# A scan stage with its 192-row outputs as 128 rows plus two half-width 64-row parts, and two decay buffers instead of three

## The diff under test

The 192 features of the graph, mamba and gate outputs are laid out as 128 rows by 512 tokens, plus the last 64 features of the first sequence in rows 0 to 63 and of the second in rows 64 to 127, by 256 tokens. One tile is thus 128 x 768 in place of 96 x 1024, and the second part is made by two matmuls of 64 columns each, for half of the tokens each. The weights are loaded in this arrangement. All decays lie in the two PSUM buffers. At the last step of each 8, TensorE sums the states ahead of its other work of that step. The last three products of the graph convolution move from the next block's steps 0 and 1 to steps 21 to 23. The output product has its bias as a matmul of its own; VectorE takes it up between scan and product of step 18, after step 17 before, and the second norm's small parts follow a step later. In the last block, fusing and second norm's end run on VectorE. In the first block the norm of the next block and the order of DMA stores are moved.

```diff
-SPARE = (5, 8, 13, 16)
-GCN_AT = {16: 4, 17: 1, 18: 4, 19: 2, 21: 2, 22: 3, 23: 3}
-GCN_TAIL = 19
+GCN_AT = {16: 4, 17: 1, 18: 4, 19: 2, 21: 3, 22: 4, 23: 4}
...
 def decay_home(k):
-    return 4 if k in SPARE else 2 * (sum(n not in SPARE for n in range(k)) % 2)
+    return 2 * (k % 2)
...
-        xg = carve(KP, KT, BT)
-        xmb = carve(KP + 1, KT, BT)
+        xg = carve(P, BT + SEQ)
+        xmb = carve(P, BT + SEQ)
...
# gcn (TensorE)
-                last = nc.tensor.matmul(ps[0:KP, 7, :], wconv[0:rows, r, m * KP:(m + 1) * KP],
-                                        xnT[j][0:rows, k, :, tap:tap + SEQ], start=(r == 0), stop=(r == CPROD - 1))
+                if m == 0:
+                    last = nc.tensor.matmul(ps[:, 7, :], wconv[0:rows, r, 0:P], xnT[j][0:rows, k, :, tap:tap + SEQ],
+                                            **flags)
+                else:
+                    for h in range(SPB):
+                        last = nc.tensor.matmul(ps[LOW * h:LOW * (h + 1), 7, 0:SEQ], wconv[0:rows, r, P:D],
+                                                xnT[j][0:rows, k, h, tap:tap + SEQ], **flags)
...
# gate_pe
-            ops = [(w, x[0:KP], k) for w, x in ((wgg, xg), (wgm, xmb)) for k in range(KT)]
-            for n, (w, x, k) in enumerate(ops):
-                last = nc.tensor.matmul(ps[0:KP, 7, :], w[:, k, m * KP:(m + 1) * KP], x[:, k, :],
-                                        start=(n == 0), stop=(n == 3))
+            if m == 0:
+
+                for h, (w, x) in enumerate(ops):
+                    if h == 1:
+                        last.then_inc(gt_rows.sem, 1)
+                        pe.wait_ge(gt_rows.sem, gt_rows.at(i))
+                    nc.tensor.matmul(ps[:, 7, :], w[:, 0, 0:P], x[:, part(0)], start=(h == 0), stop=False)
+                    for n, (w, x) in enumerate(ops):
+                        last = nc.tensor.matmul(ps[:, 7, cols(h)], w[half(h), 1, 0:P], x[half(h), part(1)],
+                                                start=False, stop=(h == 1 and n == 1))
+            else:
+                for n, (w, x) in enumerate(ops):
+                    for h in range(SPB):
+                        nc.tensor.matmul(ps[half(h), 7, 0:SEQ], w[:, 0, P:D], x[:, cols(h)], start=(n == 0), stop=False)
+                    for h in range(SPB):
+                        last = nc.tensor.matmul(ps[half(h), 7, 0:SEQ], w[half(h), 1, P:D], x[half(h), part(1)],
+                                                start=False, stop=(n == 1))
...
# out_pe
-                for k in range(KT):
-                    last = nc.tensor.matmul(tile_in(5, t), xmb[0:KP + k, k, t * P:(t + 1) * P], wout[0:KP + k, k, :],
-                                            start=(k == 0), stop=(k == KT - 1))
+                nc.tensor.matmul(tile_in(5, t), ones[:, :], b1row[:, :], start=True, stop=False)
+                nc.tensor.matmul(tile_in(5, t), xmb[:, t * P:(t + 1) * P], wout[:, 0, :], start=False, stop=False)
+                last = nc.tensor.matmul(tile_in(5, t), xmb[rows, at:at + P], wout[rows, 1, :], start=False, stop=True)
...
# body_pe
+                last_of_tile = k % (2 * GROUPS) == 2 * GROUPS - 1
+                if last_of_tile:
+                    state_sum(pe, i, k)
...
-                    if k == 0:
-                        gcn(pe, i - 1, 1 - j, GCN_TAIL, GCN_TAIL + 1)
-                    if k == 1:
-                        gcn(pe, i - 1, 1 - j, GCN_TAIL + 1, 2 * CPROD)
...
-                state_sum(pe, i, k)
+                if not last_of_tile:
+                    state_sum(pe, i, k)
...
# body_act
-                    if ahead not in SPARE:
-                        decay(act, i, ahead)
-                    if ahead + 1 in SPARE:
-                        decay(act, i, ahead + 1)
+                    decay(act, i, ahead)
...
# body_dve
+                if back and k == 18:
+                    out_dve(dve, i - 1, front)
                 if k not in ON_POOL:
                     product_dve(dve, i, j, k)
...
-                    if k == 17:
-                        out_dve(dve, i - 1, front)
```

More of the change, by code:

```diff
@@ L96, in decay_before @@
     return n
-assert (STEPS - len(SPARE)) % 2 == 0 and set(SPARE) <= set(ON_POOL)
 def nth(steps, name):
@@ L179, in build @@
         wmo = sb("wmo", [P, DT3, D])
-        wgg = sb("wgg", [KP, KT, D])
-        wgm = sb("wgm", [KP, KT, D])
-        wout = sb("wout", [KP + 1, KT, D])
+        wgg = sb("wgg", [P, KT, D])
+        wgm = sb("wgm", [P, KT, D])
+        wout = sb("wout", [P, KT, D])
         fold = sb("fold", [P, 32])
@@ L185, in build @@
         n1w, n1b = vc[:, 38:40], vc[:, 40:42]
-        gcb, cvb = vc[0:KP, 4:6], vc[0:KP, 6:8]
-        ggb, gmb = vc[0:KP, 8:10], vc[0:KP, 10:12]
+        gcb, cvb = vc[:, 4:6], vc[:, 6:8]
+        ggb, gmb = vc[:, 8:10], vc[:, 10:12]
         cw = vc[:, 12:24].rearrange("p (a b) -> p a b", b=CTAPS)
         cb, dskip = vc[:, 24:27], vc[:, 30:33]
-        xgb, gateb = vc[0:KP, 34:36], vc[0:KP, 36:38]
+        xgb, gateb = vc[:, 34:36], vc[:, 36:38]
         nega = sb("nega", [P, 2 * QS * GROUPS])
@@ L345, in build @@
         wgcn = flat(hb[0])[:, 0:2 * D].rearrange("p (k f) -> p k f", k=2)
-        gate = xnC.rearrange("p t f -> p (t f)")[0:KP, :].rearrange("p (k t) -> p k t", k=KT)
+        gate = xnC.rearrange("p t f -> p (t f)")[:, 0:BT + SEQ]
+        part = lambda m: (slice(0, BT), slice(BT, BT + SEQ))[m]
         o = xnC.rearrange("p t f -> p (t f)")[:, 0:TPB * D].rearrange("p (t f) -> p t f", t=TPB)
@@ L408, in build @@
         mo_kept = event("mamba_out_kept", KT)
+        gt_rows = event("gate_low_rows_summed")
         gt_ready = event("gate_ready", KT)
@@ L639, in _ @@
             sp.dma_start(vc[:, 38:42], d["norm1"]).then_inc(s_wc, 16)
-            for dst, name in ((wconv, "wconv"), (wxp, "wxp"), (wmo, "wmo"), (wgg, "wgg"), (wgm, "wgm")):
+            for dst, name in ((wconv, "wconv"), (wxp, "wxp"), (wmo, "wmo")):
                 sp.dma_start(dst[:, :, :], d[name]).then_inc(s_wc, 16)
-            sp.dma_start(wout[0:KP, :, :], d["wout"]).then_inc(s_wc, 16)
-            sp.dma_start(wout[KP:KP + 1, 1, :], d["outb"].rearrange("(o f) -> o f", o=1)).then_inc(s_wc, 16)
+            for dst, name in ((wgg, "wgg"), (wgm, "wgm"), (wout, "wout")):
+                sp.dma_start(dst[0:KP, 0, :], d[name][:, 0, :]).then_inc(s_wc, 16)
+                sp.dma_start(dst[KP:P, 0, :], d[name][0:P - KP, 1, :]).then_inc(s_wc, 16)
+                for h in range(2):
+                    sp.dma_start(dst[LOW * h:LOW * (h + 1), 1, :], d[name][P - KP:KP, 1, :]).then_inc(s_wc, 16)
             sp.dma_start(wdt[0:RANK, :], d["wdt"]).then_inc(s_wc, 16)
@@ L649, in _ @@
             sp.dma_start(fold[:, :], d["pick"][0:32, :].unsqueeze(1).broadcast_to([32, 4, 32])).then_inc(s_wc, 16)
-            sp.dma_start(vc[0:KP, 4:12], d["vc_fm"]).then_inc(s_wc, 16)
+            for rows, c, src in ((slice(0, KP), 4, d["vc_fm"][:, 0::2]), (slice(KP, P), 4, d["vc_fm"][0:P - KP, 1::2]),
+                                 (slice(0, LOW), 5, d["vc_fm"][P - KP:KP, 1::2]),
+                                 (slice(LOW, P), 5, d["vc_fm"][P - KP:KP, 1::2])):
+                sp.dma_start(vc[rows, c:12:2], src, allow_slow_non_contiguous=True).then_inc(s_wc, 16)
             sp.dma_start(vc[:, 12:33], d["vc_ch"]).then_inc(s_wc, 16)
@@ L664, in _ @@
             sp.sem_inc(s_alone, 1)
-            sp.wait_ge(s_wc, 16 * 44)
+            sp.wait_ge(s_wc, 16 * 55)
             sp.sem_inc(s_alone, 1)
@@ L671, in _ @@
                 sp.dma_start(dst, d[name].partition_broadcast(P)).then_inc(s_wc2, 16)
+            sp.dma_start(b1row[:, :], d["outb"].rearrange("(o f) -> o f", o=1)).then_inc(s_wc2, 16)
             spread_bc(sp, 0, 0)
-            body_sp(sp, 0, 0)
+            for f in range(DT3):
+                store(sp, 0, f)
+                if f < 2:
+                    spread(sp, 0, f)
+            for q in range(2, QS):
+                spread(sp, 0, q)
+            spread_bc(sp, 1, 1)
             with sp.Fori(0, NB // 2 - 1) as ii:
@@ L846, in fuse_gp @@
             gp.wait_ge(fuse.sem, fuse.at(i, 1))
-            nc.gpsimd.tensor_tensor(xmb[0:KP], gate, xmb[0:KP], ALU.add).then_inc(fuse.sem, 1)
+            nc.gpsimd.tensor_tensor(xmb, gate, xmb, ALU.add).then_inc(fuse.sem, 1)
         def u_gp(gp, i, j, f):
@@ L853, in u_gp @@
                 gp.wait_ge(stored[f].sem, stored[f].at(i - 1))
-                gp.wait_ge(scan.sem, scan.at(i - 1, SPARE[-1] + 1))
             else:
@@ L885, in body_gp @@
                     yz_gp(gp, i, j, 0)
-                if back and k == 19:
+                if back and k == 20:
                     root_o(gp, i - 1)
@@ L930, in _ @@
             yz_gp(gp, NB - 1, 1, 1)
-            diff_gp(gp, NB - 1)
-            fuse_gp(gp, NB - 1)
             root_o(gp, NB - 1)
-            for n in range(3):
-                tail_gp(gp, NB - 1, n)
             for i in (0, 1):
@@ L1281, in mamba_out @@
             for k in range(DT3):
```

(82 more changed lines are left out.)

9 lines of the change are left out of this document (2 added, 7 removed).

## What the kernel has to compute

```python
xn = _layernorm(x, norm1_w, norm1_b)
xc = lax.conv_general_dilated(jnp.swapaxes(xn, 1, 2), conv_w, ...)       # 7 taps, 192 -> 192
x_gcn = xn @ gcn_w + gcn_b + jnp.swapaxes(xc + conv_b[None, :, None], 1, 2)
# mamba: 384 channels, 16 states
dA = jnp.exp(dt[..., None] * A)
dBx = dt[..., None] * Bm[:, :, None, :] * xm[..., None]
h = dAt * h + dBxt                                                       # scan over the 256 tokens
y = jnp.einsum('lbdn,bln->bld', hs, Cm)
y = (y + m_D * xm) * jax.nn.silu(z)
x_mamba = y @ m_out_w                                                    # 384 -> 192
gate = jax.nn.sigmoid(x_gcn @ gate_gcn_w + gate_gcn_b + (x_mamba @ gate_mamba_w + gate_mamba_b))
fused = gate * x_gcn + (1.0 - gate) * x_mamba
out = _layernorm(fused @ out_w + out_b + residual, norm2_w, norm2_b)
```

## Where the time went without the edit

| what | before |
|---|---|
| median time | 3369.89 us |
| the profiled execution: time / span | 3367.34 / 3365.4 us |
| TensorE matmul busy | 2788.3 us (83%) |
| VectorE busy | 1857.8 us (55%) |
| ScalarE busy | 1560.0 us (46%) |
| GpSimd busy | 1984.5 us (59%) |
| in the stretch 1296 to 2200 us, inside the stage: matmul / VectorE / ScalarE / GpSimd busy | 765.49 / 769.58 / 606.14 / 800.95 of 904.00 us |

### Profiler output for the unedited kernel

How to read it: one execution, slowest core, us unless ns; L and a number is a source line. 1 busy time by engine, 2 the same in 40 slices (tenths; PEclk the granted TensorE clock), 3 DMA queues, 4 the chain that set the end, 5 groups by cost and what they waited for, 6 DMA issues and landing times. The chain is left out here.

```text
span 3365.4 us, 48904 instructions
## 1 busy us (share of the span) xinstructions
PE 2788.3 (83%) x13980; PEld 1708.6 (51%) x13981; DVE 1857.8 (55%) x2953; ACT 1560.0 (46%) x3453; POOL 1984.5 (59%) x1101
## 2 busy tenths in 40 slices
PE   3579999965988888888888888887646499999998
PEld 3457777631232332223322223232235499999998
DVE  2323332216988878888888888888647611111111
ACT  1212222225766666666676766766423233333332
POOL 5401111107889888888989889898648723323333
PEclk9859999976989989889899898998855599999999
DMA  4400000012333322333223332233023377777775
GB/s 118 111 16 15 14 14 14 5 43 93 105 108 102 101 93 77 107 105 107 86 75 105 107 107 95 76 106 108 25 99 101 109 172 163 163 160 164 163 160 118
DMA packets 169122, 320.32 MB, mean 95 GB/s; under 512 B 27716, under 2 KB 108189, under 8 KB 168774
## 3 DMA queue, kind: packets, MB, share of 16 engines
q1 hardware_dynamic: 140230, 286.95, 28.5%
q0 software_dynamic: 28800, 32.40, 5.3%
HBM read 247.28 MB, written 59.49 MB: 91 GB/s over the span
## 5 line engine op out<-in xcount | busy, mean ns | idle before, releaser
L819 POOL TENSOR_TENSOR arena<-arena 128x1024 f32<-128x1024 f32 x336 | 844.1, 2530 | 21.2 <-DMA arena<-u_scratch 18.8
L1970 DVE TENSOR_TENSOR_SCAN ps<-ps,arena 128x1024 f32<-128x1024 f32 x320 | 731.4, 2286 | 105.4 <-ACT ps L1532 78.0
L1532 ACT ACTIVATE ps<-arena,nega 128x255 f32<-128x255 f32 x1280 | 528.7, 458 | 13.1 <-DMA arena<-dt_scratch 13.1
L749 POOL DMA_INDIRECT out_dram<-arena x136 | 212.0, 1559 | 466.2 <-DMA out_dram<-arena 235.1
L1319 PE MATMUL ps<-arena,fold 128*32 128x256 f32 x3072 | 269.7, 429 | 218.8 <-DVE arena L1978 109.4
L1978 DVE TENSOR_TENSOR arena<-ps,arena 128x1024 f32<-128x1024 f32 x320 | 391.7, 1224 | 10.6
L1005 PE MATMUL ps<-arena 96*128 96x128 f32 x3264 | 388.9, 276 | 0.0
L1005 PEld LDWEIGHTS ps<-arena 96*128 96x128 f32 x3264 | 384.7, 193 | 0.0
L1261 PE MATMUL ps<-arena,wconv 128*96 128x512 f32 (+1 forms) x704 | 367.7, 651 | 2.0 <-ACT arena L1621 2.0
L1319 PEld LDWEIGHTS ps<-arena,fold 128*32 128x32 f32 x3072 | 64.4, 113 | 523.7 <-DVE arena L1978 238.9
L1467 ACT ACTIVATE arena<-ps 128x768 f32<-128x768 f32 x136 | 110.3, 811 | 454.2 <-PE ps L1005 454.2
(11 more groups left out here) (260 smaller groups left out, 4252.8 us busy)
## 6 DMA issues: line engine op xcount, KB each, us to landing
arena<-w_dram SPq DMA_DIRECT2D x136, 576.0 KB, 4.7
arena<-dt_scratch SPq DMA_DIRECT2D x96, 512.0 KB, 3.8
arena<-u_scratch SPq DMA_DIRECT2D x96, 512.0 KB, 5.1
arena<-bc_scratch SPq DMA_DIRECT2D x120, 256.0 KB, 3.7
arena<-slots_scratch SPq DMA_DIRECT2D x136, 97.0 KB, 3.4
dt_scratch<-arena SPq DMA_DIRECT2D x96, 128.0 KB
u_scratch<-arena SPq DMA_DIRECT2D x96, 128.0 KB
out_dram<-H SPq DMA_DIRECT2D x16, 384.0 KB, 2.6
```

The source lines that it names most:

```text
L749: gp.indirect_dma_start(out=out, out_offset=bass.IndirectOffsetOnAxis(ap=tok_s[j], axis=0), in_=ys[j], in_offset=None, compute_op=ALU.add) ...
L819: nc.gpsimd.tensor_tensor(quarters(hb[k % HRING]), quarters(ub[q % 2]), state_row(Bb[j][m], k), ALU.mult)\
L1532: last = nc.scalar.activation(quarter(buf, s)[:, 1:SEQ], quarter(dtb[q % 2], s)[:, 1:SEQ], ACT.Exp, scale=nega[:, c:c + 1])
L1970: V.tensor_tensor_scan(out=buf if k in ON_POOL else da, data0=da, data1=buf, initial=0.0, op0=ALU.mult, op1=ALU.add).then_inc(scan.sem, 1)
```

## Forecast, written ahead of the run

VectorE was taken to pace the mamba stage's 16 blocks: 8.3 us removed less 2.3 us added, net 6 us a block, 96 us in all, plus a few us from the last block's tail, gave 3270 us, range 3205 to 3340 us.

## Timing with the edit

The kernel now needs 1.3% less time.

The changed kernel takes 3325.12 us (median of 4 runs, 3323.17 to 3327.92) against 3368.65 us for the kernel before on the same chip: 43.5 us less, a ratio of 0.9872 with a 95% interval of 0.9860 to 0.9884. The profiled execution of after took 3326.27 us with a span of 3324.3 us. Direction as forecast, size less than half: 98 us had been forecast from 3368 us.

The account below looks back on a forecast made before the run.

Parts of the forecast that it names:

- The scan term: Four scans per block on VectorE, decays moved from SBUF to PSUM: each 0.95 us shorter, 3.8 us a block.
- The state-sum term: VectorE's 3.48 us wait for the state sum ahead of step 8's skip product goes, as TensorE sums a full tile first.
- The output term: VectorE's 4.04 us output-product wait: a 2.29 us scan goes in front, the product grows 1.4 us; 1.0 us gain counted.
- The charge for two buffers: Decays start only when the product two steps before is done; VectorE's longer waits for ScalarE cost 2.3 us a block.

## Afterwards

### Why the prediction was right in direction and wrong in size

The forecast was a sum for one block of some 104 us: 8.3 us taken off VectorE's path, 2.3 us of new waits added, 6 us net. A block got 1.99 us shorter.

**Main cause.** The kernel got faster because the decays of the four GpSimd steps moved from SBUF to PSUM. That move alone, made in the kernel before, took it to 3328.9 us (ratio 0.9885), and the whole change to 3325.1 us (0.9872); with the SBUF buffer put back into the changed kernel it took 3374.2 us (1.0011). All other parts together are worth nothing that these runs can tell: their gains and their costs cancel. Set beside the kernel with the moved decays alone, a block of the changed kernel gains 4.1 us between scans 8 and 9, from the earlier state sum, and loses 1.8 us between 9 and 10, 2.4 us between 17 and 19, around the output product, and 0.6 us between 2 and 3.

**The scan term was right in size, but not in what it is worth.** The prediction took 0.95 us for each of four scans, 3.8 us a block; the scans went from a mean of 3235 to 2278 ns, 61.2 us in all, as said. But the 0.95 us is no fixed price of a scan from SBUF. These lines of the kernel before have scans 13 and 16 with GpSimd's passes beside them:

```profile
1750.82 7.03 POOL L819 TENSOR_TENSOR arena<-arena 128x1024 f32<-128x1024 f32 x3
1755.98 4.02 DVE L1970 TENSOR_TENSOR_SCAN arena<-arena 128x1024 f32<-128x1024 f32 x1
...
1768.93 2.79 DVE L1970 TENSOR_TENSOR_SCAN arena<-arena 128x1024 f32<-128x1024 f32 x1
1769.44 6.75 POOL L819 TENSOR_TENSOR arena<-arena 128x1024 f32<-128x1024 f32 x2
```

Scan 13 ends at 1760.00 us, 2.15 us after the GpSimd pass that was running when it began (1757.85). So do the others: in 63 of the 64 scans the end lies 2.15 to 2.25 us behind the end of that pass (one scan waited for two passes more), and the time ahead of it, 0.25 us at step 8 and 1.85 us at step 13 in the mean, is what a scan waits. A pass that begins while one of these 63 scans runs ends some 2.15 us after the scan, and takes 4.2 to 4.5 us where a pass takes 2.35. The Trainium skill says that VectorE with two SBUF inputs and a GpSimd operation that reads SBUF contend for one pair of ports, which is an exclusive lock (SBUF — State Buffer, the section on who interferes with whom). The traces agree: but for that one scan, whichever came second waited until the other was done, and with the decays in PSUM all 64 scans take 2.28 us and no pass more than 2.4.

On the way to the end the saving counts differently from its length. After step 13, where it was largest (4.00 us to 2.28), it bought nothing: scan 14 waits for a decay that ScalarE starts late, and the distance from scan 13 to 14 even grew from 6.02 to 7.34 us. After step 16 and in the output product it bought more than its length: the move alone cut the wait for the output product from 107.6 to 63.7 us in all. In one block of the kernel before, scan 16 ran beside the two GpSimd passes of the last line above, 6.75 us long; with the move alone two such passes took 4.68 us:

```profile
1746.49 4.68 POOL L817 TENSOR_TENSOR arena<-arena 128x1024 f32<-128x1024 f32 x2
```

In the mean of 14 blocks GpSimd's product of step 16 began 7.20 us after the start of scan 16 in the kernel before and 3.54 us after it with the move alone, and TensorE's output product, behind it, 10.20 and 7.30 us after it. That product was also 1.0 us shorter in the mean, as the clock no longer fell in it. This part of the gain was not in the prediction.

**The state-sum term was right at its place, and half of it came back.** The wait for the state sum at step 8, put at 3.48 us, went, and the distance from scan 8 to 9 fell from 6.43 to 2.83 us. But scan 10 then waited 1.7 us for its decay, because in ScalarE's queue that decay stands behind the eviction of the first gate part, which waits for TensorE (timeline of ScalarE in the changed kernel):

```profile
1815.88 0.69 ACT L1677 ACTIVATE arena<-ps,vc 128x512 f32<-128x512 f32 x1 [3.92 <-PE ps L1319]
1816.47 1.65 ACT L1561 ACTIVATE ps<-arena,nega 128x255 f32<-128x255 f32 x4
```

The eviction itself comes hardly later than before, 5.8 us after the start of scan 8 for 5.2; it is VectorE that would now reach scan 10 at 6.3 us where it had reached it at 9.9. With this eviction moved one step later, the wait at scan 10 was gone and the kernel took 3302.7 us.

**The output term is the step that failed.** The prediction booked 1.0 us a block as a gain: a scan of 2.29 us put in front of the wait, less 1.4 us by which the product would grow, sized by its count, 8 to 12 matmuls, from the 2.88 us of one block. But 2.88 us was the product's time only where the clock stayed high. In the kernel before it took 3.86 us in the mean of 14 blocks: 2.88 us in six of them, 4.3 to 5.5 us in the eight in which the clock fell, as in the first of these lines (granted clock 0.62). With the decays moved alone it took 2.88 us in all 14, as in the second:

```profile
1674.14 4.55 PE L1305 MATMUL ps<-wout,arena 96*128 96x192 f32 x16
```

```profile
1754.11 2.88 PE L1302 MATMUL ps<-wout,arena 96*128 96x192 f32 x16
```

In the changed kernel it took 7.51 us in the mean: 3.7 us more than in the kernel before, 4.6 us more than with the decays moved alone. At the higher clock each matmul takes 0.52 us to the start of the next, where the old ones took 0.36, and the last three run at half clock. The scan put in front did its work (taking it away again cost some 18 us), and by the moved decays the product began 2.8 us sooner after scan 16 than before; its growth used up both: the wait stayed at 4.41 us a block where it had been 4.58. Beside the kernel with the decays moved alone, the stretch from scan 17 to 19 grew from 11.82 to 14.21 us, so the new output part cost 2.4 us a block where 1.0 us had been forecast as a gain. With the four bias matmuls left out the wait was 1.03 us and the kernel took 3269.1 us; that this lies at the forecast for the change, 3270 us, is a coincidence, since other terms were off too. That the nearest row's time per matmul would hold for matmuls of other shapes, and at full clock, was the wrong step. Why a matmul takes 0.52 us and not 0.36 was not separated. The Trainium skill says that changing the tiling mode, which goes by the rows and columns of a tile, drains TensorE (TensorEngine Tiling (Array Packing), Key Properties). The product here goes through tiles of 128 and 64 rows, with the bias 1, 128 and 64; the trace shows 0.52 us in both cases, against 0.36 us for 96 and 97 rows, which fits that rule and does not prove it.

**The charge for two buffers, the second miss, was too small, and put on the wrong thing.** The prediction charged 2.3 us a block for VectorE's longer waits for decays. The waits at scans 3, 10 and 14 rose together from 5.04 to 10.81 us, 5.8 us more; with the decays moved alone they rose to 8.71 us. Behind steps 5, 8 and 16 VectorE covers the decay with a scan, as forecast (scans 6 and 9 wait for nothing, scan 17 waits 0.4 us as before); behind step 13 it does not. Scan 14's wait was the largest: its decay now stands behind decay 13, which has to wait for step 11's product, and then behind ScalarE's group of table functions. This is one pass of it in the changed kernel (timeline of ScalarE, with VectorE's scans 12 and 14):

```profile
1825.16 2.29 DVE L2021 TENSOR_TENSOR_SCAN ps<-ps,arena 128x1024 f32<-128x1024 f32 x1
1825.39 1.65 ACT L1561 ACTIVATE ps<-arena,nega 128x255 f32<-128x255 f32 x4
1827.06 1.28 ACT L1631 ACT_TABLE_LOAD   x1
...
1828.35 1.84 ACT L1631 ACTIVATE arena<-ps,vc 128x512 f32<-128x512 f32 x3
1830.08 1.49 ACT L1636 ACTIVATE arena<-arena 128x1536 f32<-128x1536 f32 x1
...
1832.32 1.28 ACT L1566 ACT_TABLE_LOAD   x1
1833.61 0.59 ACT L1642 ACTIVATE PT<-ps 44x512 f32<-44x512 f32 x1
...
1834.20 1.66 ACT L1561 ACTIVATE ps<-arena,nega 128x255 f32<-128x255 f32 x4
...
1835.96 2.30 DVE L2021 TENSOR_TENSOR_SCAN ps<-ps,arena 128x1024 f32<-128x1024 f32 x1 [5.06 <-ACT ps L1561]
```

Decay 13 runs at 1825.39 us, the functions from 1827.06, decay 14 only at 1834.20. In the kernel before, decay 13 went to the third buffer and was done before product 11, so that the functions could begin at once. With that buffer back in the changed kernel the distance from scan 13 to 14 was 6.04 us again; so 1.3 us of it are the price of the buffer, and the rest of the longer wait, 1.7 us, is VectorE arriving earlier from a shorter scan 13. Scan 10's wait is no matter of buffers, as the moved eviction shows. Scan 3's, 1.0 us longer, is in part the later output product: with VectorE's part of that put back ahead of scan 18, 0.79 us of it went.

**What lay off the path, and what was left out of the sum.** What the shorter outputs of ScalarE and GpSimd bought was not separated by any run. The saving ahead of the first scan, 9.6 us, was not forecast at all; by the traces most of it comes from the reordered norm in the first block (with the moved decays alone the first scan starts at 782.08 us, no sooner than before), and in these runs it offsets what the rest costs in the later blocks (a block of the whole change is 0.6 us longer than one with the move alone). Not tried were the state-sum order alone and the new layout alone.

### What to carry to other kernels

When VectorE and GpSimd run side by side all the time, look at where each VectorE instruction with both inputs in SBUF begins inside a GpSimd pass, and each pass inside such an instruction: here the second waited for the first, and one input in PSUM freed both. Then follow the later one's queue on to what waits for it: at step 16 that chain gained more than the scan itself. When a matmul is added or reshaped, take its time from a row of the same shape and clock, not from a count, and look at several blocks; four matmuls of one row, with the fall of the clock behind them, cost 56 us here. And before a wait is booked as a gain, look at what the next in-order queue holds ahead of the instruction that VectorE will ask for next.

### What the runs showed of the hardware that was not expected

The granted clock inside the stage fell with the new layout. The windows from 900 to 2300 us, of the kernel with the decays moved alone, of the changed kernel, and of the changed kernel without bias matmuls (busy us of PE, PEld, DVE, ACT, POOL; the last three columns are the granted clock, the DMA share and GB/s):

```profile
900.00:2300.00 1400.00, 1169.17 (x4796) 403.29 (x4799) 1170.91 (x948) 949.28 (x2287) 1217.30 (x579) 0.92 0.30 99
```

```profile
900.00:2300.00 1400.00, 1197.44 (x5420) 450.06 (x5422) 1164.07 (x944) 930.85 (x2277) 1189.30 (x576) 0.84 0.29 99
```

```profile
900.00:2300.00 1400.00, 1157.88 (x5446) 429.51 (x5444) 1202.25 (x966) 958.50 (x2345) 1229.82 (x594) 0.86 0.30 101
```

TensorE's matmuls are recorded as busy for 84 to 86% of the stretch before and after the new layout, and still the mean granted clock is 0.92 without it and 0.84 with it. In the changed kernel the clock fell to the lower level in the midst of the output product, at 1752.67 us, when TensorE had been recorded as busy without a gap since 1740.69 us. What in the new shapes brings this about was not isolated. Two matmuls of 64 columns in the two halves of the array did run side by side: in the graph convolution the second of each pair starts about 0.01 us after the first, and four pairs, 16 instructions of 256 columns, took 1.95 us at the higher clock, where the four matmuls that they replace, 8 instructions of 512 columns, had taken 3.68 us; so a product's second part takes about half the time.
